# Maxima written into the score banks by ScalarE, values made token by token, and scores in twos: an attention block on one core

### Which function is being tuned?

```python
qkv = x @ W_qkv                      # W_qkv: 256 x 3072
q, k, v = jnp.split(qkv, 3, axis=-1) # each to (B, T, 16 heads, 64)
attn = jnp.einsum('bqhd,bkhd->bhqk', q, k) * DH ** (-0.5)
attn = jax.nn.softmax(attn, axis=-1)
out = jnp.einsum('bhqk,bkhd->bqhd', attn, v).reshape(Bq, Tq, INNER)
return out @ W_out + b_out
```

### What was edited?

ScalarE copies negative maxima (transposed by TensorE into a bank and kept in SBUF as `mb`) into a pair of score banks before each step, and the three products of a step's scores add to what lies there; `negs`, `qm` and their products are gone. Values are made with tokens on partitions for two pairs at once, so their transposes are gone. Scores of two steps are made one behind the other into two pairs of banks (`st[0]`, `st[1]`), with a max unit before and one after. The max units keep banks 6 and 7 alone; projections and row sums share bank 5. Cut to its core:

```diff
-        ring = [ps[:, n, :] for n in (6, 7, 2, 3, 0, 1)]
+        ring = [ps[:, n, :] for n in (6, 7, 0, 1)]
...
+OWN_UNITS = [("max", 1, n) for n in range(3, 8)]
+NEXT_UNITS = [("max", 0, n) for n in range(8)] + [("max", 1, n) for n in range(3)]
...
+def product_beside(p, d):
+    if p == PAIRS - 1:
+        return None
+    if d in (0, 1, 3, 4):
+        return p + 1, ("proj", {0: 0, 1: 1, 3: 3, 4: 2}[d])
+    if d in (6, 7) and p < PAIRS - 2:
+        return p + 2 - p % 2, ("v", 2 * (p % 2) + d - 6)
+    return None
...
@@ VectorE, maxima @@
-                        v.tensor_copy(ml[:, :, 0:P:DH], mx_v).then_inc(mx_step, 1)
-                        dve.wait_ge(mx_step, 3 * n + 2)
-                        v.tensor_tensor(ml[:, :, 1:P:DH], mx_v, ml[:, :, 0:P:DH].bitcast(F32),
-                                        ALU.subtract).then_inc(mx_step, 1)
+                    v.tensor_scalar(mlb[:, :, :], mx[:, :].unsqueeze(2).to_broadcast([P, 2 * TPC, P]), -1.0, None,
+                                    ALU.mult).then_inc(mx_step, 1)
...
@@ ScalarE @@
+            def take_sums(b, p, c):
+                g2 = (b * PAIRS + p) * 2 + c
+                act.wait_ge(sum_full, g2 + 1 + SUM_CREDIT)
+                if g2 > 0:
+                    act.wait_ge(rec_done, g2)
+                a.copy(sums[:, :], small_ps).then_inc(bank5_free, 1)
+            def take_negative_maxima(b, p, c):
+                g = b * PAIRS + p
+                act.wait_ge(neg_full, 2 * g + c + 1)
+                a.copy(mb[:, :, :], st[0]).then_inc(fill_done, 1)
+            def fill(S):
+                act.wait_ge(fill_done, S - S % TT + 1)
+                act.wait_ge(exp_done, S - 2 + 1 + EXP_CREDIT)
+                a.copy(st[S % 2], mb[:, :, :]).then_inc(fill_done, 1)
...
+                    for d in range(STEP2):
...
+                        if not last and d == 3 and p > 0:
+                            take_sums(b, p - 1, 1)
+                        if not last and d == 6:
+                            take_sums(b, p, 0)
+                        for s in (2 * d, 2 * d + 1):
+                            exponential(b, p, s)
+                        if d == 1 and p > 0:
+                            take_output(b, p - 1, 1)
+                        if d == 5:
                             take_output(b, p, 0)
+                        S = g * STEPS + 2 * d + 2
+                        if d == 3:
+                            take_negative_maxima(b, p, 1)
+                            fill(S + 1)
+                        elif d < 7:
+                            fill(S)
+                            fill(S + 1)
+                        elif not last:
+                            take_negative_maxima(b, p + 1, 0)
+                            fill(S + 1)
+                        wanted = product_beside(p, d)
+                        if wanted:
+                            projection(b, wanted[0], 1 - par, wanted[1], slot(None, b, p, wanted[1]))
...
@@ TensorE, projection (values) @@
+                    for t in range(2):
+                        ts = slice((2 * i + t) * P, (2 * i + t + 1) * P)
+                        n = 0
+                        for kin in range(KD):
+                            for w, xx in ((wvh, xnh), (wvh, xnl), (wvl, xnh)):
+                                last = mm(bank[:, t * 2 * P:(t + 1) * 2 * P], xx[:, kin, ts], w[:, kin, :], start=(n == 0), stop=(n == 5))
+                                n += 1
...
+            def negative_maxima(b, p, c, to, signal=True):
+                pe.wait_ge(mx_step, 2 * ((b * PAIRS + p) * 2 + c + 1))
+                for h in range(2):
                     for t in range(TPC):
+                        i = mm(to[:, h, t * P:(t + 1) * P], mlb[:, h * TPC + t, :], ident[:, :], is_transpose=True,
+                               start=(t == 0), stop=(t == TPC - 1), skip_group_check=True)
...
+            def scores(b, p, par, s):
+                S = (b * PAIRS + p) * STEPS + s
+                c, t = divmod(s, TT)
+                ks, qs = slice(t * P, (t + 1) * P), slice(c * CH, (c + 1) * CH)
+                pe.wait_ge(fill_done, S + 1)
+                for k, q in ((kh[par], qh[par]), (kl[par], qh[par]), (kh[par], ql[par])):
+                    for h in range(2):
+                        hs = slice(h * DH, (h + 1) * DH)
+                        i = mm(st[s % 2][:, h, :], k[hs, ks], q[hs, qs], start=False, stop=q is ql[par], skip_group_check=True)
+                i.then_inc(st_full, 1)
...
@@ TensorE, order of a double step @@
+                    for d in range(STEP2):
+                        max_unit(2 * d)
...
+                        scores(b, p, par, 2 * d)
+                        scores(b, p, par, 2 * d + 1)
+                        max_unit(2 * d + 1)
+                        if d == 3 or d == 7 and not last:
+                            pe.wait_ge(exp_done, (b * PAIRS + p) * STEPS + 2 * d + 1 + EXP_CREDIT)
+                            negative_maxima(b, p + (d == 7), 1 if d == 3 else 0, st[0])
+                        wanted = product_beside(p, d)
+                        if wanted:
+                            projection(b, wanted[0], wanted[1], slot(None, b, p, wanted[1]))
+                        if d > 0:
+                            pv(b, p, 2 * d - 2)
+                            pv(b, p, 2 * d - 1)
...
+                        wanted = sums_beside(p, d)
+                        if wanted:
+                            row_sums(b, *wanted)
```

More of the change, by code:

```diff
@@ L46 @@
 Y_CREDIT = 4
[L49 to L52, removed]
-RING_MAIN = (PAIRS - 1) * RING_PAIR + RING_LAST
[L54 to L63, removed]
+STEP2 = STEPS // 2
+RING_FIRST = {0: 7, 1: 7, 2: 8, 3: 8}
+RING_NEXT = 15
+RING_PAIR = 16
+RING_LAST = 5
+RING_MAIN = (PAIRS - 1) * RING_PAIR + RING_LAST
+BIAS_STEP = 4
+GATE_STEP = 2
+WO_SPLIT = 3
+WOL_STEP = 4
+STAT_STEPS = (1, 3)
+LEAD_STEP = 6
+REST_STEP = 7
 VECTOR_ADDS = 9
-STAT_STEPS = (3, 6)
 NORM_STEP = 8
-WOL_STEP = 8
-SPLIT_STEP = 11
+SPLIT_V_STEP = 4
+SPLIT_STEP = 13
 LN3_BEFORE = 3
@@ L112, in side_items @@
[L112 to L125, removed]
+OWN_UNITS = [("max", 1, n) for n in range(3, 8)]
+NEXT_UNITS = [("max", 0, n) for n in range(8)] + [("max", 1, n) for n in range(3)]
+LEADING = [("proj", 0), ("proj", 1), ("v", 0), ("v", 1), ("proj", 3), ("proj", 2), ("v", 2), ("v", 3)]
@@ new lines, with unit @@
+PROLOGUE = LEADING + NEXT_UNITS
+BESIDE_W1 = {2 * n + 1: item for n, item in enumerate(LEADING)}
+BESIDE_W2 = NEXT_UNITS[:8]
+AFTER_W2 = NEXT_UNITS[8:]
+def unit(p, n):
+    if n < len(OWN_UNITS):
+        return p, OWN_UNITS[n]
+    return p + 1, NEXT_UNITS[n - len(OWN_UNITS)]
+def product_beside(p, d):
[6 more added lines that the diff above has]
+    return None
@@ new lines, in sums_beside @@
+def sums_beside(p, d):
+    if d == 2 and p > 0:
+        return p - 1, 1
+    if d == 5:
+        return p, 0
+    return None
+BANK5, BANK5_FULL = {}, {}
+for p_ in range(PAIRS):
+    for d_ in range(STEP2):
+        if product_beside(p_, d_):
+            BANK5_FULL[p_, product_beside(p_, d_)[1]] = len(BANK5_FULL)
+            BANK5[p_, product_beside(p_, d_)[1]] = len(BANK5)
+        if sums_beside(p_, d_):
+            BANK5["sum", sums_beside(p_, d_)] = len(BANK5)
+BANK5["sum", (PAIRS - 1, 1)] = len(BANK5)
@@ L146, in __init__ @@
     def __init__(self, b, p=None):
-        main = 0 if p is None else p * RING_PAIR
         first = b == 0 and p is None
-        two = 0 if first else RING_FIRST + (b - (p is None)) * RING_PRO + b * RING_MAIN + main
-        self.banks = (4, 5, 0, 1) if first else (0, 1) if p is None else (2, 3, 0, 1)
-        self.base, self.k = {0: two, 1: two, 2: b * RING_MAIN + main, 3: b * RING_MAIN + main, 4: 0, 5: 0}, 0
+        two = 0 if first else RING_FIRST[0] + (b - (p is None)) * RING_NEXT + b * RING_MAIN + (0 if p is None else p * RING_PAIR)
+        self.banks = (2, 3, 0, 1) if first else (0, 1)
+        self.base, self.k = {0: two, 1: two, 2: 0, 3: 0}, 0
     def take(self):
@@ L231, in dit_kernel @@
         mx = sb("mx", [P, 8])
-        ml = sb("ml", [P, TPC, P], F32R)
+        sums = sb("sums", [P, CH])
         pb0 = place[0]
@@ L338, in dit_kernel, with slot @@
             sem("qt_full"), sem("qt_done"), sem("ctx_full"), sem("ctx_done"), sem("ya_full"), sem("ya_done"))
+        def slot(r, b, p, item):
+            if r is not None:
+                bank, before = r.take()
+                return ring[bank], ring_full[bank], ring_free[bank], before, before
+            return (small_ps, bank5_full, bank5_free, b * BANK5_FULL_B + BANK5_FULL[p, item], b * BANK5_B + BANK5[p, item])
         x_v = x.rearrange("b (p t) d -> b p t d", p=P)
@@ L390, in pair @@
                     if not last:
+                        if p % 2 == 0 and p < PAIRS - 2:
+                            load_wv(b, p // 2 + 1)
+                        elif p % 2 == 0 and b < B - 1:
+                            load_wv(b + 1, 0)
                         if p < PAIRS - 2:
@@ L483, in pair @@
```

(197 more changed lines are left out.)

354 lines of the change are left out of this document (113 added, 241 removed).

### What does the profiler show before the change?

How to read it: one execution, slowest core, us unless ns; L and a number is a source line. 1 busy time by engine, 2 the same in 40 slices (tenths; PEclk the granted TensorE clock), 3 DMA queues, 4 the chain that set the end, 5 groups by cost and what they waited for, 6 DMA issues and landing times.

```text
span 1169.8 us, 17793 instructions
## 1 busy us (share of the span) xinstructions
PE 1136.6 (97%) x7120; PEld 739.4 (63%) x7120; DVE 787.7 (67%) x1172; ACT 507.2 (43%) x648; POOL 585.6 (50%) x291
## 2 busy tenths in 40 slices
PE   6999999999999999999989999999999999999996
PEld 5565655555555555788876555555556565559985
DVE  4576665666666669875875665666666666787685
ACT  3134443444434344384243434444434444454543
POOL 2167575666767678001003767665757575721000
PEclk9899999999999999999989999999999999999999
DMA  6000000000000002201002000000000000120100
GB/s 167 15 1 15 1 15 1 15 15 1 14 1 15 1 1 73 82 1 50 1 1 86 14 2 15 1 15 1 14 1 14 1 1 1 37 73 10 37 1 36
DMA packets 29153, 24.62 MB, mean 21 GB/s; under 512 B 6160, under 2 KB 26512, under 8 KB 29072
## 3 DMA queue, kind: packets, MB, share of 16 engines
q1 hardware_dynamic: 29072, 23.49, 6.7%
HBM read 21.38 MB, written 2.10 MB: 20 GB/s over the span
## 4 chain that ended last, share of the span: by engine, by line
PE 91%; DVE 5%; ACT 2%; issue 1%; DMA 0%; SPq 0%; POOL 0%; ACTq 0%; DVEq 0%
PE ps L1301 22%; PE ps L1215 20%; PE ps L1187 15%; PE ps L1157 12%; PE ps L1227 9%; PE ps L1360 4%; PE ps L1203 2%; PE ps L1194 2%; PE ps L1167 1%; PE ps L1401 1%; ACT xT L955 1%; PE ps L1138 1%; DVE mpart L646 1%; DVE QV L867 1%; ACT xTh L952 0%
## 5 line engine op out<-in xcount | busy, mean ns | idle before, releaser
L501 POOL TENSOR_TENSOR acc<-acc,pb 128x1024 f32<-128x1024 f32 x180 | 445.5, 2475 | 165.3 <-ACT pb L1034 150.5
L646 DVE TENSOR_REDUCE mpart<-ps 128x1 f32<-128x512 f32 x512 | 318.7, 683 | 237.9 <-PE ps L1187 237.8
L1034 ACT ACTIVATE pb<-ps 128x1024 f32<-128x1024 f32 x256 | 262.1, 1027 | 419.1 <-PE ps L1301 419.1
L1215 PE MATMUL ps<-pb,vn 128*64 128x512 f32 x1024 | 247.5, 605 | 0.0
L1301 PE MATMUL ps<-pt 64*128 64x512 f32 x1536 | 235.1, 410 | 0.7 <-ACT qm L988 0.7
L1301 PEld LDWEIGHTS ps<-pt 64*128 64x128 f32 x1536 | 125.1, 184 | 135.0 <-issue 68.9
L1187 PE MATMUL ps<-pt 64*128 64x512 f32 x1536 | 202.7, 394 | 1.1 <-DVE gates L550 1.1
L1187 PEld LDWEIGHTS ps<-pt 64*128 64x128 f32 x1536 | 144.3, 186 | 37.4 <-issue 4.4
L501 POOL TENSOR_TENSOR acc<-pb 128x1024 f32<-128x1024 f32 x30 | 71.9, 2395 | 132.3 <-ACT pb L1034 132.3
L1215 PEld LDWEIGHTS ps<-pb,vn 128*64 128x64 f32 x1024 | 62.3, 136 | 111.0 <-issue 109.3
L455 POOL TENSOR_SCALAR veps<-mv 128x4 f32<-128x4 f32 x16 | 4.3, 268 | 221.9 <-DVE mv L587 221.7
(11 more groups left out here) (155 smaller groups left out, 1432.5 us busy)
## 6 DMA issues: line engine op xcount, KB each, us to landing
wraw<-in_L_cond_W_qkv_dram SPq DMA_DIRECT2D x32, 192.0 KB, 2.9
xs<-in_x_dram SPq DMA_DIRECT2D x4, 512.0 KB, 4.6
Wof<-in_L_cond_W_out_dram SPq DMA_DIRECT2D x2, 1024.0 KB, 5.2
W1s<-in_L_cond_W_dram SPq DMA_DIRECT2D x2, 1024.0 KB, 4.8
W2s<-in_L_cond_W_dram SPq DMA_DIRECT2D x2, 1024.0 KB, 7.1
out_dram<-xs SPq DMA_DIRECT2D x4, 512.0 KB, 2.6
Wm<-in_L_cond_W_mod_dram SPq DMA_DIRECT2D x2, 512.0 KB, 6.2
x_next<-in_x_dram SPq DMA_DIRECT2D x2, 512.0 KB, 6.8
```

What stands on the lines that cost most here:

```text
L501: g_.tensor_tensor(acc[:, c, :, :], other, pb[:, s % 4, :, :], ALU.add).then_inc(presum_done, 1)
L646: v.tensor_reduce(mpart[:, h * TPC + t, kc:kc + 1], ring[bank], AX.X, ALU.max).then_inc(ring_free[bank], 1)
L1034: a.activation(pb[:, s % 4, :, :], st[s % 2 if apart(p, s) else 0], ACT.Exp, scale=DH ** -0.5).then_inc(exp_done, 1)
L1215: i = mm(o_ps[hs, :], vn[par][:, t, hs], pb[:, s % 4, h, :], start=(t == 0), stop=(t == TT - 1))
```

### How long did it take before?

| | before |
|---|---|
| measured | 1167.48 us, median of 3 (1166.76 to 1170.25) |
| profiled execution's own time | 1171.54 us |
| its span | 1169.8 us |
| TensorE matmul busy | 1136.6 us, 97% |
| VectorE busy | 787.7 us, 67% |
| GpSimd busy | 585.6 us, 50% |
| ScalarE busy | 507.2 us, 43% |
| mean granted clock of TensorE | 0.99 |
| chain that ended last | PE 91%, DVE 5%, ACT 2% |

### What was predicted before the run?

TensorE was taken to set the time, if no other engine's chain took its place. 1167.5 - 56 saved on TensorE + 16 for last pairs + 13 for waits at two max banks = 1140 us, between 1113 and 1169.

### What happened to the run time?

Change in run time: +2.7%.

The changed kernel took 1199.72 us (median of 4 runs, 1197.77 to 1203.63), the kernel before 1168.87 beside it: a ratio of 1.0269, 95% interval 1.0236 to 1.0303. It is slower by 31 us, where 1140 us, 28 less, had been forecast. The profiled execution of the changed kernel took 1197.77 us with a span of 1195.9 at a mean granted clock of 0.991 (0.99 before), so the clock is not the difference.

What follows compares the result with a forecast made beforehand.

Steps and rivals of the forecast that it cites:

- What TensorE would save: On TensorE, products and transposes removed less transposes added: 56 us net, a pair near 48.8 us.
- 59 us for the products with the maxima: On TensorE, two products with the row of maxima removed in each of 256 steps, 0.23 us a step: 59 us saved.
- 16 for the transposes of values: On TensorE, transposes of the values removed, about 1.0 us a pair without the overlap: 16 us saved.
- 19 for more transposes of maxima: On TensorE, eight transposes of maxima in place of four per half, 0.6 us more, 32 times: 19 us added.
- The absolute length of a pair: TensorE busy for all of 52.30 us in one pair before; a pair near 48.8 us after.
- Late by 0.1 us per double step, 13 us: At the two max banks, two 0.68 us reductions beside 1.4 us of scores; late 0.1 us, 13 us over 128.
- The way to the other side: VectorE's subtraction waits for ScalarE's projection copy behind two fills; TensorE waits 0.5 us per double step, 64 us: 1191 us.
- just fits: ScalarE's two exponentials and two fills, about 5.2 us, against TensorE's double step: 4.7 plus row sums, 6.1 with projection.
- the 16 us for the last pairs: In each batch's last pair, ScalarE's chain is longer than TensorE's work: 8 us lost per batch, 16 in all.

Runs made afterwards that it cites:

- both waits out: The changed kernel with maxima over half of the keys and ScalarE's copy of the first half's output between the sixth double step's two exponentials: 1136.06 us.

### Why was the prediction wrong?

**The main cause.** The change leaves the max units two PSUM banks and puts one unit before and one after the two scores. The second unit may only start when VectorE has reduced both banks of the first, 1.29 us for the two plus the way there and back, and the twelve score products in between last 1.37 us. So TensorE stops at the end of the scores in every double step of the pairs that have a next pair beside them: the scores take 1.63 us to the next group's start. With reductions that read half of the columns, and TensorE's program as it was, the scores took 1.37 us, a pair 52.8 us in place of 55.9, and the kernel 1153.2 us in place of 1199.7. The same edit in the kernel before, which has four banks, moved that by 2 us. The 46 us are therefore the changed kernel's own wait for these reductions, and they exceed the 31 by which it was slower.

What this wait took away is the saving. Of the 26.1 us between the two profiled executions only 3.6 lie in the first seven pairs of the two batches, which came out about as long as before. The rest lies where nothing had been counted or where the saving did not show: 5.7 us ahead of the first scores, 7.9 between the first batch's output product and the second batch's scores, 7.7 in the last pairs and 1.2 behind them.

**A second wait.** In the sixth double step there is no projection, and the values' product meets ScalarE's copy of the output before, made behind both exponentials: 0.86 us. With the copy between the exponentials the kernel took 1190.5 us, 9 less; with short reductions as well it was worth 17 (1153.2 to 1136.1). The forecast had no term for this wait. With short reductions and the early copy together the kernel took 1136.1 us, 64 less, and this lies near the forecast of 1140 in part by luck: the short reductions also take out the 13 us that had been allowed for the two banks, while the way to the first scores and the way from batch to batch were still 3.8 and 3.7 us longer than before, which had not been counted.

**What TensorE would save: right in its sum, with single terms that cancel.** The forecast took 59 us for the products with the maxima, 16 for the transposes of values, less 19 for more transposes of maxima: 56 us, 3.5 a pair. With both waits out a pair was 51.89 us against 55.25 before, 3.36 less, with TensorE busy for all but 0.33 us. The transposes of maxima cost 0.53 us a pair more than before (1.70 and 1.17), where 1.2 had been taken; the projections with the value products cost 0.69 more (9.57 and 8.88), where nothing had been. The scores fell by 5.6 us and the max units, now in twice as many groups, rose by 2.0: 3.5 net, where 3.7 had been taken for the products with the maxima. The absolute length of a pair given, 52.30 before and 48.8 after, was wrong, as the window read was not a whole pair; the difference was not touched by that.

**"Late by 0.1 us per double step, 13 us": the step that failed.** The forecast gave TensorE's wait at the two banks 0.1 us in each of 128 double steps. It set two reductions (1.37 us) against the scores (1.4 us) as if both began together, and did not work the 0.1 out. The trace has the reductions begin 0.19 us after the scores do, when the last product of the max unit has drained, and TensorE start 0.15 us after they end: 0.19 + 1.29 + 0.15 = 1.63. A wait of 0.26 us eight times is 2.1 us a pair, 29 over fourteen pairs. On top, where VectorE came late at the turn of a pair (its subtraction of the output's rest took 2.85 us beside GpSimd's add), the scores took 2.01 us once a pair (with short reductions that subtraction took 1.27 us and the scores 1.37); and the max units cost 0.6 us more a pair than with short reductions. In all the short reductions won 46 us, where the term for this wait was 13. The Trainium skill, page Perfetto Trace Analysis, section Optimization Strategy, says that the same gap repeating on the engine that should be saturated can mean too little SBUF or PSUM for the next tile. The trace agrees: 0.26 us eight times a pair, at a ring cut from four banks to two. No run gave the units more banks again, so that this would end the wait is not shown.

**The way to the other side: near in time by luck, partly right in mechanism.** The forecast's strongest danger was a wait of 0.5 us per double step at the two banks, 1191 us. The place was right and the wait about half of that; the wait for the output and the longer stretches outside the pairs made up the time. The reason was right only in part: the danger blamed VectorE's subtraction of the projection's rest, late behind ScalarE's fills. With the fills cut to 16 columns the subtraction had no such delay to wait for, and a pair went from 55.86 to 55.80 us. The wait is there with VectorE idle before it (0.88 us idle before one such pair of reductions).

**The fills: "just fits" was right; the 16 us for the last pairs were near in size, but not the fills' doing.** The forecast let two exponentials and two fills just fit into a double step, and took 8 us per batch for the last pair, where they would not. With ScalarE's 222 fills cut to 16 columns (0.20 us in place of 1.03) the kernel took 1195.6 us, about 4 less; of the 2.7 us between the profiled executions of these two 2.6 lie in the first pair of each batch. The two last pairs, from their first transposes of maxima to the output product, took 44.5 and 44.3 us before and 47.3 and 49.3 in the changed kernel: 7.7 more, and 14.7 against a forecast that credits each with 3.5 us of saving. But with the small fills they took 47.2 and 49.2: TensorE's waits for fills there (1.41 and 0.39 us) went, and its wait before the output product grew from 0.86 to 3.70.

**What stays open.** More than two banks for the max units were not tried, since all eight are taken; that more banks would do what short reductions did is argued only. The changed kernel also begins its scores 5.7 us later than the one before (56.95 and 51.27 us after the start) and spends 7.9 us more from the first batch's output product to the second batch's scores; with short reductions and the early copy 3.8 and 3.7 of these are left. What holds it there, and in the last pairs, was not tested.

### What carries over to other kernels?

When products are taken away from the engine that sets the time, work out again what each remaining wait has to hide behind: the shorter group may no longer cover the reader of its bank. Count the reader's time from the last product's drain to the next start, not only its busy time; here 0.34 us of handover made 1.29 us too long for 1.37. And move a stage only after asking which other engine's work its new place meets: making a projection before the second max unit, to give VectorE more time, cost 41 us.

### What did the runs show of the hardware?

A VectorE instruction with two operands in SBUF took much longer when it began during an add of GpSimd: the multiplication 2.63 us in place of 0.68 (with the projection made before the second max unit), the subtraction of 128x1024 2.85 us in the changed kernel and 1.22 in the one before. The Trainium skill, page SBUF — State Buffer, section "SBUF: two separate sides", calls the port pair that the two share an exclusive lock, held for a whole instruction. The trace agrees in the case of the subtraction: it was issued at 277.25, GpSimd's adds ended at 279.01, and it ended at 280.10, 1.09 us behind them. The multiplication ended at 269.25, 0.55 us behind the add that it had begun in.

```profile
277.25 2.85 DVE L728 TENSOR_TENSOR OTl<-OT,OTh 128x1024 fp32r<-128x1024 f32 x1
276.64 2.36 POOL L539 TENSOR_TENSOR acc<-acc,pb 128x1024 f32<-128x1024 f32 x1
```

Where VectorE began first, the add was the longer one. With the short reductions the same subtraction took 1.27 us and the add behind it 3.17 in place of 2.4:

```profile
263.60 1.27 DVE L728 TENSOR_TENSOR OTl<-OT,OTh 128x1024 fp32r<-128x1024 f32 x1
263.92 3.17 POOL L539 TENSOR_TENSOR acc<-acc,pb 128x1024 f32<-128x1024 f32 x1
```

In the kernel before, where the two began within 0.01 us of each other (320.18 and 320.17), the subtraction took its 1.22 us and the add 3.48. No run here took GpSimd's adds away, so the cause is argued from this timing.

When TensorE had worked 0.98 us in a stretch of 4, its granted clock in the next 4 us was 0.57 on average, near the lower of its two levels (1.2 and 2.4 GHz), and 1.00 again after that; the values' product there took 3.29 us in place of 1.94.
